# Attention steps of a cross-attention and FP4 feed-forward kernel: transposes at new places, joined P V runs, and three loads issued later

## What was changed

`AHEAD` goes from 26 to 22. The three K parts move to later slots, on TensorE and on ScalarE, and so do the Q parts. The transpose of the maxima moves from (2,0) to (2,3), behind the first output transpose, which moves from (2,2) to (2,1). `values` issues its two halves (k = 0 and 1) together, once per group of heads, at (0,2), (1,1), (2,2) and (3,3). On VectorE the maxima's parts, the weights' limits and inverses and the first output follow. The ones, W up and W down are issued by SyncE behind batch 1's Q copies instead of ahead of them.

```diff
-AHEAD = 26
+AHEAD = 22
@@ SyncE, attention_step
                     stack(KS[r], KP[st.slot(LEAD, 2)], (0, 1, 2, 0, 1, 0), r)
-                    if st.first == 1 - LEAD:
-                        load_rest()
...
                     stack(QS[r_q(st)], QP[st.slot(LEAD, 2)], (0, 0, 0, 1, 1, 2), r_q(st))
                     if st.first == 1 - LEAD:
+                        load_rest()
                         load(3, 3)
@@ ScalarE, attention_step
                         exp(st, g, j)
-                        if (g, j) == (0, 0) and st.has(GRID):
+                        for n, at in enumerate(((0, 3), (1, 1), (1, 2))):
+                            if (g, j) == at and st.has(LEAD):
+                                part_out(KP[st.slot(LEAD, 2)], TA, n, k_tr, k_out, st)
+                        if (g, j) == (0, 3) and st.has(GRID):
...
-                        for n, at in enumerate(((0, 1), (1, 0), (1, 2))):
-                            if (g, j) == at and st.has(LEAD):
-                                part_out(KP[st.slot(LEAD, 2)], TA, n, k_tr, k_out, st)
-                        if (g, j) == (0, 3) and st.has(-1):
+                        if (g, j) == (0, 2) and st.has(-1):
                             evacuate(st, -1, 1)
-                        for n, at in enumerate(((1, 3), (2, 2), (3, 1))):
+                        for n, at in enumerate(((2, 1), (2, 3), (3, 3))):
...
-                        if (g, j) == (2, 3) and st.has(0):
+                        if (g, j) == (3, 1) and st.has(0):
                             evacuate(st, 0, 0)
@@ VectorE, attention_step
-                        if (g, j) == (1, 2) and st.has(SCALE):
+                        if (g, j) == (2, 3) and st.has(SCALE):
                             weight_limits(st)
-                        if (g, j) == (2, 3) and st.has(SCALE):
+                        if (g, j) == (3, 1) and st.has(SCALE):
                             weight_inverses(st)
...
-                        if (g, j) == (1, 2) and st.has(1):
+                        if (g, j) == (2, 2) and st.has(1):
                             maxima_high(st)
                             maxima_low(st)
-                        if (g, j) == (2, 0) and st.has(1):
+                        if (g, j) == (2, 3) and st.has(1):
                             maxima_out(st)
-                        if (g, j) == (2, 3) and st.has(-1):
+                        if (g, j) == (2, 1) and st.has(-1):
                             denominators(st, 0)
                             output(st, 0)
@@ TensorE: maxima waits for the first output, outputs(1) for the maxima
-                pe.wait_ge(o_norm, st.times(-1, 2))
+                pe.wait_ge(o_norm, st.times(-1, 2, 1))
...
-                if q == 0 and st.has(1):
+                if q == 1 and st.has(1):
                     pe.wait_ge(mt_ready, st.times(1, 1, 1))
@@ TensorE, values(st, g): both halves in one call
-                for j in range(HG):
-                    last = nc.tensor.matmul(PV[32 * j:32 * (j + 1), g % 2, :], VA[r][:, k, HG * g + j, :],
-                                            P[g % 2][:, j, k, :], start=(k == 0), stop=(k == QT - 1))
-                if k == QT - 1:
-                    last.then_inc(pv_done, 1)
+                for k in range(QT):
+                    for j in range(HG):
+                        last = nc.tensor.matmul(PV[32 * j:32 * (j + 1), g % 2, :], VA[r][:, k, HG * g + j, :],
+                                                P[g % 2][:, j, k, :], start=(k == 0), stop=(k == QT - 1))
+                last.then_inc(pv_done, 1)
@@ TensorE, attention_step
-                        for n, at in enumerate(((0, 0), (0, 3), (1, 1))):
+                        for n, at in enumerate(((0, 3), (1, 1), (1, 3))):
                             if (g, j) == at and st.has(LEAD):
                                 keys(st, n)
-                        for n, at in enumerate(((1, 2), (2, 1), (3, 0))):
+                        for n, at in enumerate(((1, 3), (2, 3), (3, 2))):
                             if (g, j) == at and st.has(LEAD):
                                 queries(st, n)
-                        if (g, j) == (2, 0) and st.has(1):
+                        if (g, j) == (2, 3) and st.has(1):
                             maxima(st)
-                        if (g, j) == (2, 2) and st.has(-1):
+                        if (g, j) == (2, 1) and st.has(-1):
                             outputs(st, 0)
...
-                        if j == 1:
-                            values(st, g, 0)
-                        if j == 3:
-                            values(st, g, 1)
+                        if (g, j) == ((0, 2), (1, 1), (2, 2), (3, 3))[g]:
+                            values(st, g)
```

More of the change, by code:

```diff
@@ L1021, in max_scores, with values @@
                 last.then_inc(mx_ready, 1)
-            def values(st, g, k):
+            def values(st, g):
                 off, g = (0, g - 1) if g else (-1, NG - 1)
@@ L1029, in values @@
                 r = st.slot(off, 2)
[L1030 to L1035, removed]
-                for j in range(HG):
-                    last = nc.tensor.matmul(PV[32 * j:32 * (j + 1), g % 2, :], VA[r][:, k, HG * g + j, :],
-                                            P[g % 2][:, j, k, :], start=(k == 0), stop=(k == QT - 1))
-                if k == QT - 1:
-                    last.then_inc(pv_done, 1)
+                pe.wait_ge(exp_done, st.times(off, H, HG * (g + 1)))
+                if g == 0:
+                    pe.wait_ge(v_ready, st.times(off, 1, 1))
+                if g % 2 == 0:
+                    pe.wait_ge(pv_out, st.times(off, 2, g // 2))
+                for k in range(QT):
[3 more added lines that the diff above has]
+                last.then_inc(pv_done, 1)
             def transpose_weights(n):
```

## What the kernel has to compute

```python
# x, ctx: (16, 256, 256) f32; 16 heads of 16; w_gate, w_up (704, 256), w_down (256, 704)
x = x + attention(q=layernorm(x), k=ctx, v=ctx)      # softmax(q k^T / 4) v, per head
h = silu(fp4_linear(n, w_gate)) * fp4_linear(n, w_up)   # n = layernorm(x)
return x + fp4_linear(h, w_down)
# fp4_linear quantises input and weight in blocks of 16 to the E2M1 grid, then multiplies in f32
```

## Where the time went without the edit

| | before |
|---|---|
| median of 3 runs | 563.47 us (560.26 to 563.6) |
| the profiled execution's own time | 563.32 us |
| its span in the trace | 561.5 us |
| granted TensorE clock, mean over the execution | 0.988 |
| PE busy | 518.8 us (92%) |
| VectorE (DVE) busy | 453.3 us (81%) |
| ScalarE (ACT) busy | 366.8 us (65%) |

### One profiled run, no edit

The page is one execution under the profiler, slowest core; times in us unless marked ns, Lnnn a source line. Parts: engine busy times, 40 slices in busy tenths (PEclk is TensorE's granted clock), DMA queues, the critical chain, the costliest instruction groups (busy, mean ns, idle before and its releaser), DMA issues.

```text
span 561.5 us, 13946 instructions
## 1 busy us (share of the span) xinstructions
PE 518.8 (92%) x4132; PEld 386.5 (69%) x4132; DVE 453.3 (81%) x1175; ACT 366.8 (65%) x707; POOL 270.7 (48%) x391
## 2 busy tenths in 40 slices
PE   4749999999999999999986789999999999999996
PEld 2325555555555555555543689999999999999996
DVE  3558888889888888898845488888888988888764
ACT  3216878787788778787786356666666666666553
POOL 5013344443435354342343466666666666666543
PEclk9999999999999999999999689999999999999999
DMA  6794454445445444423000000000000000000000
GB/s 199 189 201 116 133 152 126 120 118 150 118 128 150 113 115 131 138 78 104 3 3 1 2 0 22 20 19 19 19 12 16 19 19 19 19 19 19 20 20 29
DMA packets 43799, 40.63 MB, mean 72 GB/s; under 512 B 4728, under 2 KB 43512, under 8 KB 43768
## 3 DMA queue, kind: packets, MB, share of 16 engines
q1 hardware_dynamic: 43768, 40.26, 25.9%
HBM read 10.55 MB, written 4.19 MB: 26 GB/s over the span
## 4 chain that ended last, share of the span: by engine, by line
PE 81%; issue 5%; ACT 4%; SPq 3%; DVE 2%; POOL 2%; DMA 2%; ACTq 0%; DVEq 0%; POOLq 0%
PE SC L1089 20%; PE PV L1037 12%; PE PV L1089 12%; PE SC L1005 11%; PE MX L1019 9%; PE T L1114 4%; PE T L944 3%; PE T L951 3%; PE T L988 3%; PE T L1119 2%; ACT KP L522 2%; ACT P L531 1%; DMA QS<-QP 1%; SPq L291 1%; PE SC L1114 1%
## 5 line engine op out<-in xcount | busy, mean ns | idle before, releaser
L678 DVE TENSOR_REDUCE MF<-MX 128x2 f32<-128x512 f32 x256 | 170.0, 687 | 37.8 <-PE MX L1019 34.8
L531 ACT ACTIVATE P<-SC 128x512 f32<-128x512 f32 x256 | 148.0, 599 | 45.2 <-PE SC L1005 43.2
L1019 PE MATMUL MX<-KS,QS 96*128 96x256 bf16 x512 | 104.2, 288 | 11.9 <-DMA QS<-QP 8.2
L1005 PE MATMUL SC<-QS,KS 98*128 98x256 bf16 x512 | 99.4, 277 | 0.8 <-ACT P L531 0.5
L1037 PE MATMUL PV<-P,VA 128*32 128x256 f32 x1024 | 82.4, 395 | 0.0
L1005 PEld LDWEIGHTS SC<-QS,KS 98*128 98x128 bf16 x512 | 39.1, 98 | 58.6 <-ACT P L531 31.9
L480 POOL TENSOR_TENSOR HQ<-HN,hscale 128x704 f32<-128x704 f32 x31 | 43.2, 1394 | 60.6 <-DVE HN L835 60.6
L1019 PEld LDWEIGHTS MX<-KS,QS 96*128 96x128 bf16 x512 | 47.8, 101 | 33.5 <-DVE MF L678 17.1
L1089 PE MATMUL SC<-WH,XH 128*128 128x352 f32 x256 | 68.5, 350 | 0.0
L610 ACT ACTIVATE HH<-T 128x768 fp32r<-128x768 f32 x31 | 25.3, 815 | 65.9 <-PE T L1114 65.9
L1089 PE MATMUL SC<-WH,XL 128*128 128x352 f32 x256 | 62.8, 327 | 0.0
(11 more groups left out here) (134 smaller groups left out, 1023.3 us busy)
## 6 DMA issues: line engine op xcount, KB each, us to landing
KS<-KP SPq DMA_DIRECT2D x96, 128.0 KB, 2.4
QS<-QP SPq DMA_DIRECT2D x96, 128.0 KB, 2.4
X<-in_x SPq DMA_DIRECT2D x16, 256.0 KB, 2.8
C<-in_ctx SPq DMA_DIRECT2D x16, 256.0 KB, 3.0
out<-OB SPq DMA_DIRECT2D x32, 128.0 KB, 1.7
W<-in_L_ffn_w_down SPq DMA_DIRECT2D x1, 704.0 KB, 8.2
W<-in_L_ffn_w_gate SPq DMA_DIRECT2D x1, 640.0 KB, 4.4
W<-in_L_ffn_w_up SPq DMA_DIRECT2D x1, 640.0 KB, 5.3
```

The lines of the kernel that those rows point to most:

```text
L531: nc.scalar.activation(P[g % 2][:, j, :, :], SC[h % 3][:, :, :], ACT.Exp, scale=0.25).then_inc(exp_done, 1)
L678: nc.vector.tensor_reduce(MF[st.slot(off, 2)][:, :, h:h + 1], MX[h % 2][:, :, :], AX.X, ALU.max, negate=True).then_inc(mx_done, 1)
L1005: last = nc.tensor.matmul(SC[h % 3][:, k, :], KS[r][0:ROWS, h, k * 128:(k + 1) * 128], QS[r][0:ROWS, h, :], start=True, stop=True)
L1019: last = nc.tensor.matmul(MX[h % 2][:, q, :], QS[r][0:PROD, h, q * 128:(q + 1) * 128], KS[r][0:PROD, h, :], start=True, stop=True)
```

## Measured

Faster: a run takes 3.2% less time than it did.

| | before | after |
|---|---|---|
| median | 561.97 us (4 runs, 560.26 to 563.6) | 544.46 us (4 runs, 544.28 to 544.61) |
| ratio | | 0.9678, 95% interval 0.9649 to 0.9706 |
| span of the profiled execution | 561.5 us | 542.5 us |
| PE / VectorE / ScalarE busy | 518.8 / 453.3 / 366.8 us | 494.1 / 453.1 / 360.9 us |
| a step of the attention (the same operation, one step on) | 16.57 us | 15.04 us (the KN flip at 152.31 and 167.35) |

The account below looks back on a forecast made before the run. The prediction took TensorE to bound the attention steps from about 45 to 285 us, with waits for transfers before. It summed 5 + 1.5 + 11 = 17.5 us off 563.5, so 546 us, range 536 to 557.

Parts of the forecast that it names:

- 5 us from issuing the ones, W up and W down behind batch 1's Q copies: In the front, turning round the issue order removes most of TensorE's 6.06 us wait for batch 1's Q stack: about 5 us.
- 1.5 us from AHEAD 22 instead of 26: Before the first scores, four VectorE-paced maxima of about 0.7 us each move later, at 0.22 each: about 1.5 us net.
- The charge of 0.22 us for each of them: After the first scores, TensorE must fit in each of the four moved maxima at 0.22 us.
- 10 to 11 us from the steady steps: In 13 full attention steps, 1.0 us each, 13 us, less what VectorE gives back: 10 to 11 us.
- the second K remainder: In each steady step, two slots between flip, copy and remainder remove about 0.6 us of a 0.91 us gap.
- the joined P V runs: In each steady step, each joined pair loses one turnaround of 0.1 us, 0.4 us a step.
- VectorE, with 14.5 us of work a step, gives back some: In steps of then 15.6 us, VectorE gives back part of the 13 us through the two MX banks.
- The way to the other side: Joined runs starve VectorE, late row maxima cost about 1.2 us a step, the front's wait shifts: about 570 us; slower 0.06.

## Looking back

### Why the prediction was right in time and direction, and where its sum was not

The forecast was 546 us (536 to 557), and the kernel takes 544.46, 17.5 us less than before. The main cause is the new places of the transposes and copies in a step, those of the three K parts above all: with these undone alone, the changed kernel took 559.96 us, and a step of the attention took 16.21 us instead of 15.04. They are needed and not enough: put alone into the kernel before they took 2.3 us off. The joining of the P V runs carries the smaller part, 4.0 us: without it the changed kernel took 548.46 us. The terms of the forecast, one by one:

- *5 us from issuing the ones, W up and W down behind batch 1's Q copies, since PE stood 6.06 us for the Q stack.* This step failed. With the loads put back in front the kernel took 544.13 us, the same. The wait only moved: the maxima rows of batch 0, a copy of 16 KB, are issued behind the weights and the next K copies in either order, and the first scores need them. In the changed kernel PE waited 6.80 us for them, with the loads back 4.31 for the Q stack and 0.77 for the rows; the first scores then even started 2 us earlier, a lead that was gone by the end of the attention. The forecast looked at one wait and not at what the first scores need last. With W up and W down behind the maxima rows the first scores started at 37.8 instead of 43.1 and the kernel took 540.1 us. The Trainium skill ("DMA: Bandwidth & Descriptors", "Queues, rings and completion order") says that on each DMA engine descriptors are consumed in ring order. The traces agree with it: the 16 KB copy released PE 7.48 us after its issue behind the weights, and 2.95 us without them ahead.
- *1.5 us from AHEAD 22 instead of 26.* AHEAD is how many heads the maxima run ahead of the scores. The forecast was right in mechanism and too small; its own figures (four maxima of 0.7 us less 0.22 each) give 1.9 and not 1.5. With 26 put back the kernel took 550.68 us, 6.2 more. Ahead of the first scores it was 2.8 us (45.89 against 43.13), the four maxima of 0.7 us. The charge of 0.22 us for each of them later was not seen: the attention steps are not longer for it, and two of the first three are 2.0 us shorter together, for a reason left open. A further 1.8 us lie behind the attention, where the run with 26 had a lower granted clock for a while (0.66 against 1.00 of full speed over 5 us), and may not be AHEAD's.
- *Nothing for what the later K slots do to the front.* This term was left out. Put alone into the kernel before, they delayed the K copies and the Q stack behind them: TensorE waited 8.04 us for the stack instead of 6.06, and the first scores started at 48.41 us instead of 44.67. In the whole change AHEAD 22 makes up for this. Together the forecast had 6.5 us for the front; the first scores came 1.5 us earlier (43.13 against 44.67) and the first of the output transposes at an unmoved slot 3.4.
- *10 to 11 us from the steady steps, 1.0 us in each of 13 before what VectorE gives back.* Measured: a step went from 16.57 to 15.04 us, 1.5 less. By the output transposes at the unmoved slot, twelve steps gave 16.0 us, and the last three took 1.1 us longer: 15.0 us in all. The parts were sized wrongly, and they aren't additive. For the second K remainder (the last of the three K parts, which TensorE can transpose only after a ScalarE copy of the one before), 0.6 us a step was forecast; the new K places alone gave 0.54, while taken out of the whole change they cost 1.17 us a step (16.21 less 15.04). For the joined P V runs 0.1 us a pair was estimated and 0.22 measured, 0.9 us of PE time a step. Yet alone they gave nothing (564.52 us against 562.1: the freed time was waited away at the K copy, at the first output and at the two banks of the maxima), and on top of the places 0.34 us a step (15.38 without them, 15.04 with).
- *VectorE, with 14.5 us of work a step, gives back some.* This held: in the changed kernel it is busy 19.26 of 20 us. With each maximum read over half its columns a step fell to 14.44 us and the kernel to 535.16 us, with PE busy 20.00 of 20 us. So 0.6 us a step of what PE could do is lost to VectorE.
- *The way to the other side* was joined runs that starve VectorE and maxima rows that come late in each step. It did not come about in the whole change: from 60 to 260 us VectorE waited 5.3 us for the maxima's products (19.2 before), and the scores' weight loads 3.3 us for the maxima rows. With the joining alone in the kernel before, some of it shows: over the whole kernel VectorE waited 39.2 us for the maxima's products instead of 34.8, the weight loads of these products waited 0.7 us more a step for VectorE to free a bank, and the kernel took 2.4 us longer.

That the total came out within 2 us is luck: the sum was 6.5 us in the front and 11 in the attention steps, and the two profiled executions, whose spans differ by 19.0 us, have 3.4 up to the first output transposes (1.5 of it ahead of the first scores), 15.0 in the steps behind and 0.6 after them. That the places and the joining had to come together was not seen: joining alone 2.4 us slower, K places alone 2.3 us faster, the whole 17.5 faster. Which of the remaining moves (Q parts, outputs, maxima, weights' limits) is needed beside the K places was not tried one by one.

### What to carry to other kernels

In a software pipeline with one fixed order for each engine, count the engine's own work in a step and compare it with the step. Here TensorE's was 14.4 us with the P V runs joined, as the run with the shorter maxima shows, and 0.9 more with them apart, so of the 16.57 us about 1.2 were waits in loops through other engines. These loops had to be stretched over enough slots together: with the K loop left short, 15.5 of the 17.5 us were lost again. Once they are loose, the next busiest engine sets the step, and further savings on the first count only in part. In the front, ask which transfer the first steady operation needs last, and issue ahead of it only what is needed before; moving the loads to the other side of a transfer that is also needed changed which wait was seen and not the kernel's time. And count the steps that differ, here the last three: they gave back 1.1 us of what the others had gained.

### What the runs showed of the hardware

- Eight P V instructions on four column groups take 0.66 us of TensorE's time between other products, sixteen in a row 1.10: eight more in the same run cost 0.44 us, so going from full-array products to column groups and back costs about 0.22 us here.
- The VectorE maximum over 128x512 in PSUM took 685 ns on average, over 128x256 424 ns: half the columns, 62% of the time. So 0.16 us of each is not the columns' (twice 424 less 685).
- A copy of 16 KB released its waiter 7.48 us after its issue with the weights and a K stack issued ahead of it, and 2.95 us after it with the K stack ahead and the weights behind.
- The granted clock fell in one profiled execution and not in another of nearly the same kernel: behind the same wait of 1.79 us in TensorE it was 0.56 of full speed from 270 to 273 us with the weights issued early, and 1.00 with them issued late; the same sixteen P V instructions took 1.94 and 1.07 us.
